# Attention with FP4 feed-forward on one core: one matrix for queries and keys, the second norm on ScalarE, a quarter of the maximum subtraction on GpSimd

## The chip, the core and the metric

One core of a Trainium2 chip. The time is that of the device for one launch, in microseconds (us); below it stands as the median of several runs. The profile comes from one execution with the hardware profiler.

## What is computed

One transformer layer over x of 2048 rows of 128 columns, all float32:

```
n = layernorm(x);  q = n Wq' + bq;  k = n Wk' + bk;  v = n Wv' + bv
s = q k'                                   (2048 x 2048, one head)
t = 0.5 + 0.2 sigmoid(s) + 0.15 tanh(s) + 0.1 relu(s)
x = x + (softmax(t) v) Wo' + bo
m = layernorm(x)
h = silu(F(m) F(w_gate)') * (F(m) F(w_up)')   (352 columns)
x = x + F(h) F(w_down)'
```

F rounds each block of 16 values to the FP4 grid, scaled by the block's largest magnitude.

## The kernel before

Rows are handled in 16 tiles of 128, all of x stays on the chip. Each engine has its own queue, an order written out by hand, and semaphores between them; nothing else sets the order.

**Start.** SP's queue loads x in four chunks of four tiles, then three bias columns, bo and the feed-forward weights; ScalarE's queue loads Wk, Wq, Wo, Wv. Per pair of tiles VectorE takes the statistics (`statistics`), GpSimd the power -0.5 (`inverse_deviations`), VectorE or ScalarE normalises (`normalize`; ScalarE the pairs in `NORM_ACT`, for which VectorE's `shift` makes the bias). TensorE transposes four tiles into a bank (`row_transposes`), ScalarE copies it to `xnT` (`evacuate_rows`). `projection("k" or "q", g)` makes a group of 512 columns of keys or queries; ScalarE adds the bias and rounds to float16 (`evacuate_projection`), VectorE takes what was lost (`remainder`), so that scores come from three float16 products (`scores_half`, one call for 1024 keys, L1344). Values are made with Wv and Wo as one matrix (`value_weights`, `value_rows`); `value_bias_columns`, `value_bias` and `output_bias` put bv through Wo into `bo_rows`. `idle_products` are products with the identity that nothing reads. The feed-forward weights are rounded by VectorE, ScalarE and GpSimd together and transposed (`gate_up_transposes`, `down_transposes`).

**Attention of tile i.** ScalarE takes tanh of half the scores, tanh, and relu (`half_score_tanh`, `score_tanh`, `rectify`, each per half of the keys). VectorE adds (`tanh_sum`, L822), then adds relu and keeps the running maximum (`theta`, L835), then subtracts the maximum from all 2048 columns (`below_maximum`, L842; of tile 15 by quarters, L847). TensorE transposes a quarter of the keys into a bank (`transposes(i, g)`, L1351), ScalarE takes the exponential (`exponential`, L485), TensorE multiplies with the values (`values(i, g)`, L1363), whose last column is the denominator. VectorE: `inverse_denominator`, `residual`, `statistics2`, `aggregate2`, `variance_eps2`; GpSimd `inverse_deviation` (L331); VectorE `normalize2` (L876).

**Feed-forward.** A step n quantises the 128 normalised columns of one tile together with the 352 hidden ones of the tile two before (`STEPS`; at the end they part: step 15 has hidden 13, 16 the rows of 15, 17 and 18 hidden 14 and 15). VectorE `row_maxima`, `row_scales` (L907), `row_inverses`; GpSimd `scaled_rows` (L336); ScalarE `magnitudes`; VectorE `round_up`, `round_off`; GpSimd `fp4_rows` (L344). Steps 16 and 18 (`LATE`) have both products on VectorE (L930, L938). TensorE `ffn_transposes`, ScalarE `evacuate_ffn`, TensorE `gate`, `up` and `down`; ScalarE `half_tanh`, VectorE `gate_tanh`, `times_up`, `result`; SP stores the tile.

A wait of TensorE's that the change touches:

```
def transposes(i, g, b):
    claim(b, s_exp[g], i + 1)
    pe.wait_ge(s_below, below_count(i, g))
```

## Time and profile before

| | us |
|---|---|
| median of 3 runs (lowest, highest) | 207.02 (206.89, 207.2) |
| the profiled execution | 207.02 |
| its span, first to last instruction | 205.0 |
| TensorE busy in the span | 196.7 |
| VectorE busy | 188.8 |
| ScalarE busy | 162.7 |
| GpSimd busy | 68.6 |

In the rows PE is TensorE's products, PEld its weight loads, DVE VectorE, ACT ScalarE, POOL GpSimd; a q behind a name is an engine's queue. Times are in us unless marked ns. Successive instructions of an engine overlap a little, so their durations add up to somewhat more than the distance of their starts; products of TensorE overlap most (a product of 128 x 128 in float32 shows as two of 275 ns that start 0.11 us apart).

### The profile page before, as it was taken

What the parts mean: (1) busy time and instruction counts of PE and PEld (TensorE: products, weight loads), DVE (VectorE), ACT (ScalarE), POOL (GpSimd) and SP (SyncE); (2) the same over time, 40 slices, a digit from 0 to 9 for tenths busy, and PEclk for the clock granted to TensorE, in tenths of its full rate; (3) what the DMA queues carried; (4) which work ended last, traced back from release to release, by engine and by line L of the source; (5) the groups of instructions that cost most, each with busy time, mean ns of one, the idle gap of its engine ahead of it and who ended that gap; (6) DMA issues with size and microseconds to landing.
All of it is one profiled execution on the core that took longest, in us unless ns stands there. A gap on an engine that the chain in (4) does not pass through costs nothing.

```text
span 205.0 us, 4039 instructions
## 1 busy us (share of the span) xinstructions
PE 196.7 (96%) x1370; PEld 159.1 (78%) x1370; DVE 188.8 (92%) x436; ACT 162.7 (79%) x244; POOL 68.6 (33%) x89
## 2 busy tenths in 40 slices
PE   7899989999999999999999999999999999999794
PEld 7845668687888887787878888878787879897683
DVE  0999999999999999999999999999999999989781
ACT  2179999999999998989898998889997898543220
POOL 1553555014273405050414112513231543244310
PEclk9999999999999999999999999999999999999999
DMA  5700000000000000000000000000000000000000
GB/s 144 220 11 2 3 0 0 5 0 0 3 0 0 2 3 0 0 17 1 14 0 16 2 0 16 13 0 16 0 13 3 3 0 16 0 13 26 23 18 26
DMA packets 4921, 3.21 MB, mean 16 GB/s; under 512 B 870, under 2 KB 4390, under 8 KB 4902
## 3 DMA queue, kind: packets, MB, share of 16 engines
q1 hardware_dynamic: 4326, 2.71, 4.6%
q10 hardware_dynamic: 576, 0.26, 0.5%
q8 instruction: 11, 0.18, 0.4%
q14 instruction: 8, 0.07, 0.1%
HBM read 1.92 MB, written 1.05 MB: 14 GB/s over the span
## 4 chain that ended last, share of the span: by engine, by line
PE 76%; DVE 14%; issue 3%; ACT 3%; DMA 2%; POOL 1%; DVEq 0%; ACTq 0%; POOLq 0%
PE ps L1363 25%; PE ps L1344 19%; PE ps L1351 13%; PE ps L1392 5%; PE ps L1374 4%; PE ps L1382 3%; PE ps L1402 3%; DMA x_sb<-in_L_attn_x_dram 2%; PE ps L1287 2%; DVE xn L747 1%; DVE ub L835 1%; DVE stats L729 1%; DVE qsc L899 1%; PE ps L1308 1%; ACT ps L479 1%
## 5 line engine op out<-in xcount | busy, mean ns | idle before, releaser
L1363 PE MATMUL ps<-vo,probT 128*128 128x129 f32 x512 | 67.7, 275 | 0.0
L1363 PEld LDWEIGHTS ps<-vo,probT 128*128 128x128 f32 x512 | 63.5, 192 | 4.0 <-issue 0.7
L485 ACT ACTIVATE probT<-ps 128x512 f32<-128x512 f32 x64 | 38.1, 609 | 7.8 <-PE ps L1351 7.3
L822 DVE SCALAR_TENSOR_TENSOR th<-th 128x1024 f32<-128x1024 f32 x32 | 39.0, 1217 | 0.1
L1351 PE MATMUL ps<-ident,ub 128*128 128x128 f32 x256 | 36.8, 273 | 0.3 <-ACT probT L485 0.3
L473 ACT ACTIVATE th<-ps 128x1024 f32<-128x1024 f32 x32 | 33.1, 1036 | 2.1 <-PE ps L1344 2.0
L336 POOL TENSOR_TENSOR qv<-qsrc,qsc 128x480 f32<-128x480 f32 (+2 forms) x17 | 16.4, 965 | 54.9 <-DVE qsc L913 54.9
L1351 PEld LDWEIGHTS ps<-ident,ub 128*128 128x128 f32 x256 | 30.0, 141 | 4.9 <-issue 0.5
L479 ACT ACTIVATE ps<-ps 128x1024 f32<-128x1024 f32 x32 | 33.6, 1050 | 0.0
L476 ACT ACTIVATE th<-ps 128x1024 f32<-128x1024 f32 x32 | 33.3, 1042 | 0.0
L331 POOL TENSOR_TENSOR rs<-ve,minus_half 128x1 f32<-128x1 f32 x16 | 14.0, 877 | 31.1 <-DVE ve L869 31.1
L344 POOL TENSOR_TENSOR qdst<-qv,qsc 128x480 f32<-128x480 f32 (+2 forms) x17 | 16.4, 967 | 22.7 <-DVE qv L924 22.7
L835 DVE CUSTOM_DVE_ANT_0 ub<-ps,th,rmax 128x1024 f32<-128x1024 f32 x16 | 20.4, 1278 | 0.2
L835 DVE CUSTOM_DVE_ANT_0 ub<-ps,th 128x1024 f32<-128x1024 f32 x16 | 19.4, 1213 | 0.4 <-ACT ps L479 0.2
L1344 PE MATMUL ps<-kT_hi,qT_hi 128*128 128x512 f16 x64 | 19.1, 379 | 0.7 <-DVE rmax L835 0.7
L842 DVE TENSOR_SCALAR ub<-ub,rmax 128x2048 f32<-128x2048 f32 x15 | 19.2, 1280 | 0.1
L1344 PE MATMUL ps<-kT_hi,qT_lo 128*128 128x512 f16 x64 | 19.0, 379 | 0.0
L1344 PE MATMUL ps<-kT_lo,qT_hi 128*128 128x512 f16 x64 | 19.0, 379 | 0.0
L1411 PE MATMUL ps<-ident 128*128 128x128 f32 x104 | 15.4, 309 | 1.5 <-POOL ident L287 1.5
L1411 PEld LDWEIGHTS ps<-ident 128*128 128x128 f32 x104 | 14.8, 224 | 1.9 <-POOL ident L287 1.5
L518 ACT COPY ffT<-ps 128x512 f32<-128x512 f32 (+2 forms) x19 | 10.1, 534 | 7.5 <-PE ps L1402 7.5
L508 ACT ACTIVATE qm<-qv 128x480 f32<-128x480 f32 (+2 forms) x19 | 10.3, 541 | 6.4 <-POOL qv L336 3.4
(96 smaller groups left out, 290.5 us busy)
## 6 DMA issues: line engine op xcount, KB each, us to landing
x_sb<-in_L_attn_x_dram SPq DMA_DIRECT2D x4, 256.0 KB, 4.9
out_dram<-xbo SPq DMA_DIRECT2D x16, 64.0 KB, 1.7
wgu_in<-in_L_ffn_w_gate_dram SPq DMA_DIRECT2D x1, 176.0 KB
wgu_in<-in_L_ffn_w_up_dram SPq DMA_DIRECT2D x1, 176.0 KB
wd_in<-in_L_ffn_w_down_dram SPq DMA_DIRECT2D x1, 176.0 KB, 5.8
w_in<-in_L_attn_Wk_dram ACTq DMA_DIRECT2D x1, 64.0 KB, 3.9
w_in<-in_L_attn_Wq_dram ACTq DMA_DIRECT2D x1, 64.0 KB, 4.7
w_in<-in_L_attn_Wo_dram ACTq DMA_DIRECT2D x1, 64.0 KB, 5.0
```

The source lines that it names most:

```text
L336: nc.gpsimd.tensor_tensor(blocks(qv[:, n % 2, c]), blocks(qsrc[:, n % 2, c]), over(scales_of(n)[:, 2, :]), ALU.mult).then_inc(s_v, 1)
L473: nc.scalar.activation(th1[:, i % 2, half(h)], scores[h], ACT.Tanh, scale=0.5)
L476: nc.scalar.activation(th2[:, i % 2, half(h)], scores[h], ACT.Tanh).then_inc(s_tanh[h], 1)
L479: nc.scalar.activation(scores[h], scores[h], ACT.Relu).then_inc(s_relu[h], 1)
L485: nc.scalar.activation(probT[:, i % 2, bank_cols(g)], ps[:, b, :], ACT.Exp, scale=0.1).then_inc(s_exp[g], 1)
L822: nc.vector.scalar_tensor_tensor(out=t, in0=th2[:, i % 2, half(h)], scalar=1.5, in1=t, op0=ALU.mult, op1=ALU.add).then_inc(s_sum[h], 1)
L835: nc.vector.tensor_tensor_reduce(out=ub[:, i % 2, half(h)], in0=scores[h], in1=th1[:, i % 2, half(h)], scale=1.0, scalar=start, op0=ALU.ad ...
L842: nc.vector.tensor_scalar(t, t, rmax[:, i % 2, 1:2], None, ALU.subtract).then_inc(s_below, 1)
L1344: ins = nc.tensor.matmul(scores[h][:, c], q[:, cols], k[:, kc], start=first, stop=last)
L1351: ins = nc.tensor.transpose(ps[:, b, (t % 4) * P:(t % 4 + 1) * P], ub[:, i % 2, t * P:(t + 1) * P], ident[:, :])
L1363: ins = nc.tensor.matmul(ps_pv, probT[:, i % 2, t * P:(t + 1) * P], vo[:, t, 0:VC], start=t == 0, stop=t == NT - 1)
L1411: nc.tensor.matmul(ps[:, b, 0:P], ident[:, :], ident[:, :], start=True, stop=True)
```

## The change

1. **One matrix for queries and keys.** ScalarE takes from every row of Wk, Wq and Wv its mean, the bias counted in (`weight_means`, `centred_weights`); since a normalised row sums to zero, these matrices times (normalised row - 1) give the negative projection with its bias. `weight_product` multiplies the two for keys and queries into `qkT`. Keys become `qkT` times `xnT`; queries are the rows of `xnT` (now less 1) themselves, and GpSimd makes their float16 halves (`query_rows`, `query_remainders`). The query projections go, with their evacuations and remainders, and the three steps of the value bias. Of the weights only Wo is transposed.
2. **Loads.** ScalarE's queue has Wk, bk, Wq, bq, Wo and chunks 2 and 3 of x; SP's has chunks 0 and 1, Wv, bv, bo and the rest.
3. **First norm.** ScalarE normalises six of the eight pairs instead of two.
4. **Second norm on ScalarE.** `normalize2` is an activation with scale and bias; GpSimd makes the bias with two one-column operations (`minus_mean`).
5. **Maximum.** VectorE's `below_maximum_quarters` takes the first three quarters of the keys, GpSimd's `below_maximum_quarter` the last, for tiles 0 to 14; `transposes(i, 3)` waits for GpSimd.
6. **Late steps.** The products of steps 16 and 18 are GpSimd's too.
7. **Order.** All queues are written anew; fewer idle products in the middle (4 for 7).

```diff
-    NORM_ACT = (5, 7)
+    NORM_ACT = (1, 3, 4, 5, 6, 7)
...
-            for c in range(4):
+            for c in range(2):
                 sp.dma_start(x_sb[:, 4 * c:4 * c + 4, :], x_rows[:, 4 * c:4 * c + 4, :]).then_inc(s_xin[c], 16)
-            for n, b in enumerate((bk, bq, bv)):
-                sp.dma_start(bias_col[:, n:n + 1], b.rearrange("(p a) -> p a", a=1)).then_inc(s_bias, 16)
+            sp.dma_start(w_in[:, 2, 0:D], Wv).then_inc(s_w["v"], 16)
+            sp.dma_start(w_in[:, 2, D:D + 1], bv.rearrange("(p a) -> p a", a=1)).then_inc(s_w["v"], 16)
...
+            def query_rows(g):
+
+                pool.wait_ge(s_out["x"], g + 1)
+                nc.gpsimd.tensor_copy(qT_hi[:, bank_cols(g)], xnT[:, bank_cols(g)]).then_inc(s_qhi, 1)
+
+            def query_remainders(g):
+                pool.wait_ge(s_qhi, g + 1)
+                nc.gpsimd.tensor_tensor(qT_lo[:, bank_cols(g)], xnT[:, bank_cols(g)], qT_hi[:, bank_cols(g)],
+                                        ALU.subtract).then_inc(s_rest["q"], 1)
...
+            def below_maximum_quarter(i, g):
+                pool.wait_ge(s_u[1], i + 1)
+                t = ub[:, i % 2, bank_cols(g)]
+                nc.gpsimd.tensor_tensor(t, t, rmax[:, i % 2, 1:2].broadcast_to([P, BANK]),
+                                        ALU.subtract).then_inc(s_below_pool, 1)
...
+            def minus_mean(i):
+
+                pool.wait_ge(s_rs, i + 1)
+                nc.gpsimd.tensor_tensor(shift2[:, 0:1], mv2[:, 0:1], rs2[:, :], ALU.mult).then_inc(s_shift, 1)
+                pool.wait_ge(s_shift, 2 * i + 1)
+                nc.gpsimd.tensor_tensor(shift2[:, 1:2], zero_col[:, :], shift2[:, 0:1],
+                                        ALU.subtract).then_inc(s_shift, 1)
...
             for j in range(6, 10):
+                below_maximum_quarter(j - 2, 3)
                 fp4_rows(j - 4)
+                inverse_deviation(j - 3)
+                minus_mean(j - 3)
                 scaled_rows(j - 3)
-                inverse_deviation(j - 2)
...
-            for n, w in enumerate((Wk, Wq, Wo, Wv)):
-                act.dma_start(w_in[:, n, :], w).then_inc(s_w, 16)
+            for a, (kind, w, bias) in enumerate((("k", Wk, bk), ("q", Wq, bq))):
+                act.dma_start(w_in[:, a, 0:D], w).then_inc(s_w[kind], 16)
+                act.dma_start(w_in[:, a, D:D + 1], bias.rearrange("(p a) -> p a", a=1)).then_inc(s_w[kind], 16)
+            act.dma_start(w_in[:, 3, 0:D], Wo).then_inc(s_w["o"], 16)
+            for c in range(2, 4):
+                act.dma_start(x_sb[:, 4 * c:4 * c + 4, :], x_rows[:, 4 * c:4 * c + 4, :]).then_inc(s_xin[c], 16)
...
+            def weight_means(kind):
+                act.wait_ge(s_w[kind], 32)
+                a = ("k", "q", "v").index(kind)
+                nc.scalar.activation(w_scaled[:, a, 0:D + 1], w_in[:, a, 0:D + 1], ACT.Identity, scale=1.0 / D,
+                                     accum_out=w_mean[:, a:a + 1]).then_inc(s_wmean[kind], 1)
+
+            def centred_weights(kind):
+                act.wait_ge(s_wmean[kind], 1)
+                a = ("k", "q", "v").index(kind)
+                nc.scalar.activation(wc[:, a, :], w_in[:, a, 0:D], ACT.Identity, bias=w_mean[:, a:a + 1],
+                                     scale=-1.0).then_inc(s_wc[kind], 1)
...
+            def normalize2(i):
+                n = step_of_rows(i)
+                act.wait_ge(s_shift, 2 * i + 2)
+
+                wait(act, s_v, last_rows(n) + 1)
+                nc.scalar.activation(qsrc[:, n % 2, 0:D], xbo[:, i, :], ACT.Identity, bias=shift2[:, 1:2],
+                                     scale=rs2[:, :]).then_inc(s_nm, 1)
...
+            weight_means("k")
+            weight_means("q")
+            centred_weights("q")
+            weight_means("v")
+            centred_weights("v")
+            centred_weights("k")
+            normalize(0, 1)
+            evacuate_weights(7)
+            evacuate_product(5)
+            normalize(1, 1)
             evacuate_rows(0, 4)
...
-            def below_maximum(i):
+            def below_maximum_quarters(i):
+
                 dve.wait_ge(s_u[1], i + 1)
-                t = ub[:, i % 2, :]
+                t = ub[:, i % 2, 0:3 * BANK]
                 nc.vector.tensor_scalar(t, t, rmax[:, i % 2, 1:2], None, ALU.subtract).then_inc(s_below, 1)
...
+            def weight_product(b):
+
+                claim(b, s_out["qk"], 1)
+                pe.wait_ge(s_wc["k"], 1)
+                pe.wait_ge(s_wc["q"], 1)
+                nc.tensor.matmul(ps[:, b, 0:D], wc[:, 0, :], wc[:, 1, :], start=True, stop=True).then_inc(s_mm["qk"], 1)
...
             def transposes(i, g, b):
                 claim(b, s_exp[g], i + 1)
-                pe.wait_ge(s_below, below_count(i, g))
+                if g == 3 and i < NT - 1:
+                    pe.wait_ge(s_below_pool, i + 1)
+                else:
+                    pe.wait_ge(s_below, below_count(i, g))
...
+            values(14, 3)
             ffn_transposes(12, 4)
-            values(14, 3)
+            down(9)
             gate(12)
-            transposes(15, 0, 0)
             up(12)
             transposes(15, 1, 1)
             values(15, 0)
...
             values(15, 2)
+            ffn_transposes(13, 4)
             values(15, 3)
-            down(9)
-            ffn_transposes(13, 4)
+            gate(13)
             down(10)
-            gate(13)
             up(13)
```

## Rows read from the trace of the kernel before

**Rows 1.** the page: busy time and chain by engine.

```profile
PE 196.7 (96%) x1370; PEld 159.1 (78%) x1370; DVE 188.8 (92%) x436; ACT 162.7 (79%) x244; POOL 68.6 (33%) x89
...
PE 76%; DVE 14%; issue 3%; ACT 3%; DMA 2%; POOL 1%; DVEq 0%; ACTq 0%; POOLq 0%
```

**Rows 2.** busy time by stage: engine, busy us, (instructions); TensorE's clock, DMA.

```profile
40.00:50.00 10.00, 10.00 (x68) 7.39 (x67) 9.91 (x24) 10.00 (x16) 1.99 (x5) 1.00 0.00 1
...
100.00:110.00 10.00, 10.00 (x74) 8.19 (x74) 9.85 (x22) 8.91 (x14) 2.94 (x3) 1.00 0.03 9
```

**Rows 3.** TensorE's waits, 60 to 182 us: us in total, times, longest.

```profile
PE ps L1351 <- ACT probT L485: 0.3, 1, 0.3
```

**Rows 4.** TensorE in order of time: start us, us, instruction.

```profile
28.44 0.60 PE L1344 MATMUL ps<-kT_hi,qT_hi 128*128 128x512 f16 x2 [0.67 <-DVE rmax L835]
...
98.60 1.04 PE L1351 MATMUL ps<-ident,ub 128*128 128x128 f32 x8
...
108.80 1.04 PE L1351 MATMUL ps<-ident,ub 128*128 128x128 f32 x8
```

**Rows 5.** ScalarE and its queue in order of time, the start.

```profile
2.14 0.45 ACTq L424 DMA_DIRECT2D w_in<-in_L_attn_Wv_dram  x1
...
13.32 0.88 ACT L436 ACTIVATE xn<-x_sb,nmr,rstd 128x128 f32<-128x128 f32 x2 [0.15 <-DVE nmr L740]
...
18.29 1.02 ACT L473 ACTIVATE th<-ps 128x1024 f32<-128x1024 f32 x1 [0.43 <-PE ps L1344]
```

**Rows 6.** DMA issues: KB each, median us from issue to landing.

```profile
x_sb<-in_L_attn_x_dram SPq DMA_DIRECT2D x4, 256.0 KB, 4.9
```

**Rows 7.** groups by line and shape: busy us, mean ns.

```profile
L842 DVE TENSOR_SCALAR ub<-ub,rmax 128x2048 f32<-128x2048 f32 x15 | 19.2, 1280 | 0.1
...
L331 POOL TENSOR_TENSOR rs<-ve,minus_half 128x1 f32<-128x1 f32 x16 | 14.0, 877 | 31.1 <-DVE ve L869 31.1
...
L344 POOL TENSOR_TENSOR qdst<-qv,qsc 128x480 f32<-128x480 f32 x13 | 13.2, 1012 | 16.8 <-DVE qv L924 16.8
...
L876 DVE TENSOR_SCALAR qsrc<-xbo,mv,rs 128x128 f32<-128x128 f32 x16 | 5.6, 352 | 1.1 <-POOL rs L331 1.1
...
L447 ACT ACTIVATE qT_hi<-ps,bias_col 128x512 f16<-128x512 f32 x4 | 2.8, 710 | 0.2 <-PE ps L1287 0.2
...
L430 ACT COPY xnT<-ps 128x512 f32<-128x512 f32 x4 | 2.3, 580 | 0.0
...
L847 DVE TENSOR_SCALAR ub<-ub,rmax 128x512 f32<-128x512 f32 x4 | 1.7, 456 | 0.0
...
L344 POOL TENSOR_TENSOR qdst<-qv,qsc 128x352 f32<-128x352 f32 x2 | 1.6, 786 | 4.1 <-DVE qv L924 4.1
```

**Rows 8.** VectorE in order of time, its first instructions.

```profile
4.72 0.49 DVE L729 BATCH_NORM_STATS2 stats<-x_sb 128x6 f32<-128x128 f32 x2 [4.72 <-DMA x_sb<-in_L_attn_x_dram]
```

**Rows 9.** the chain in order of time, one query projection.

```profile
47.13 0.86 PE ps L1287 x2
```

**Rows 10.** GpSimd in order of time, from 165 us.

```profile
166.88 1.86 POOL L336 TENSOR_TENSOR qv<-qsrc,qsc 128x480 f32<-128x480 f32 x1 [2.64 <-DVE qsc L913]
...
188.28 0.79 POOL L336 TENSOR_TENSOR qv<-qsrc,qsc 128x352 f32<-128x352 f32 x1 [1.38 <-DVE qsc L913]
```

**Rows 11.** VectorE in order of time, from 165 us.

```profile
166.72 1.16 DVE L822 SCALAR_TENSOR_TENSOR th<-th 128x1024 f32<-128x1024 f32 x1
...
182.34 0.17 DVE L851 RECIPROCAL rden<-ps 128x1 f32<-128x1 f32 x1
...
187.46 0.34 DVE L876 TENSOR_SCALAR qsrc<-xbo,mv,rs 128x128 f32<-128x128 f32 x1
...
188.38 0.71 DVE L907 TENSOR_SCALAR qsc<-qsc 128x8 f32<-128x8 f32 x1
...
192.70 0.23 DVE L938 TENSOR_TENSOR qdst<-qv,qsc 128x128 f32<-128x128 f32 x1
...
199.84 0.52 DVE L938 TENSOR_TENSOR qdst<-qv,qsc 128x352 f32<-128x352 f32 x1
```

More of the change, by code:

```diff
@@ L375, in _ @@
-            residual_row(11)
-            residual_row(12)
-            multiply_down()
+            inverse_deviation(0)
+            minus_mean(0)
+            below_maximum_quarter(2, 3)
+            residual_row(10)
+            scaled_rows(0)
+            query_rows(3)
+            inverse_deviation(1)
+            fp4_rows(0)
+            minus_mean(1)
+            below_maximum_quarter(3, 3)
+            for i in range(11, 15):
+                residual_row(i)
             scaled_rows(1)
@@ L1049, in _ @@
[L1049 to L1059 removed]
+            variance_eps2(3)
+            theta(5, 1)
+            below_maximum_quarters(5)
+            row_maxima(3)
@@ L1068, in _ @@
                 aggregate2(j - 2)
-                round_up(j - 3)
-            variance_eps2(7)
-            result(2)
-            round_off(6)
-            normalize2(7)
-            theta(9, 1)
-            row_maxima(7)
-            below_maximum(9)
-            row_scales(7)
-            tanh_sum(10, 0)
-            row_inverses(7)
+                variance_eps2(j - 2)
+                theta(j, 1)
+                below_maximum_quarters(j)
+                row_maxima(j - 2)
+                tanh_sum(j + 1, 0)
@@ L1135, in _ @@
+            row_inverses(9)
+            times_up(8)
+            residual(10)
+            statistics2(10)
+            tanh_sum(12, 1)
+            round_up(9)
+            aggregate2(10)
+            variance_eps2(10)
+            theta(12, 1)
+            round_off(9)
+            tanh_sum(13, 0)
+            result(5)
             theta(13, 0)
+            below_maximum_quarters(12)
             row_maxima(10)
+            inverse_denominator(11)
+            row_scales(10)
+            residual(11)
@@ L1160, in _ @@
             residual(12)
             times_up(10)
+            tanh_sum(14, 1)
             statistics2(12)
+            round_off(11)
+            theta(14, 1)
             aggregate2(12)
-            tanh_sum(14, 1)
+            tanh_sum(15, 0)
             variance_eps2(12)
-            round_up(11)
-            round_off(11)
-            normalize2(12)
-            theta(14, 1)
+            below_maximum_quarters(14)
+            theta(15, 0)
+            result(7)
             row_maxima(12)
-            below_maximum(14)
@@ L1227, in _ @@
             row_inverses(16)
+            gate_tanh(14)
             result(11)
-            scaled_rows(16)
-            gate_tanh(14)
             round_up(15)
@@ L1540, in _ @@
             transposes(10, 1, 5)
-            down(5)
+            down(4)
+            transposes(10, 2, 4)
             values(10, 0)
-            transposes(10, 2, 4)
+            transposes(10, 3, 5)
             values(10, 1)
             ffn_transposes(8, 4)
-            transposes(10, 3, 5)
+            scores_half(12, 1)
             values(10, 2)
             gate(8)
-            scores_half(12, 1)
+            values(10, 3)
             up(8)
-            values(10, 3)
             transposes(11, 0, 4)
```

735 lines of the change are left out of this document (350 added, 385 removed).

## The prediction

> **What bounds the kernel now.** I read the busy line first: TensorE works 96% of the span, VectorE 92%, ScalarE 79%, GpSimd 33% [rows 1]. Two engines are near their limit, so the share alone does not name the bound. The chain says TensorE for 76%, VectorE for 14% [rows 1]. The table by stage parts them: at 100 to 110 us TensorE is busy all 10.00 us, VectorE 9.85, ScalarE 8.91; at 40 to 50 us ScalarE is full too [rows 2]. The waits of 60 to 182 us settle it: TensorE waited 0.3 us in all [rows 3]. One row tile takes 10.2 us there, the distance of two like groups of transposes of neighbouring tiles (98.60 and 108.80 [rows 4]), and that is TensorE's own work. So up to about 182 us an edit is worth what it takes off TensorE, or what it shortens before TensorE is full (at about 28 us) or after the last attention product. VectorE's savings are worth nothing by themselves in the middle. The start and the tail are chains through all engines.
>
> **A. The start, up to the second half of scores of tile 1.** Before, this product waits for VectorE's `theta(0, 1)` and starts at 28.44 [rows 4]. After, ScalarE has more to do first. Its queue issues seven transfers at 0.45 us each where it had four, the last at 2.14 [rows 5], and then loads its table; both are over before the data land. bq is the fourth of them now, so issued at 2.1; chunks of x took 4.9 us to land (median [rows 6]), so 7.0. Five of six new weight operations lie behind that, about 0.3 each: 8.5. Then its queue holds, up to `half_score_tanh(0, 0)`: six normalised pairs (0.88 a pair, 0.8 with the overlap of successive instructions), eight evacuations 512 wide, `evacuate_values(0)` among them (0.58 each, 0.5 with overlap) and three small ones of 0.2 [rows 5, 7]: 4.8 + 4.0 + 0.6 = 9.4, so 17.9, and 0.4 of waits for TensorE, 18.3. Before it is 18.29 [rows 5]: nothing won or lost. Chunk 2 of x is now the sixth transfer of ScalarE's queue, issued at about 3.1; at 4.9 to landing it is there at 8.0. VectorE, which starts at 4.72 [rows 8] and takes 0.8 per pair of statistics, needs it at 8.0, and `normalize(0, 0)` is queued behind it. A landing 0.8 late moves the whole start by 0.8, since ScalarE's third pair needs what VectorE does next.
> From 18.3 on, the queues of ScalarE and VectorE are both full before. Removed before `theta(0, 1)`: of query group 0 and 1, an evacuation each on ScalarE (0.71 [rows 7]) and a remainder each on VectorE, and VectorE's bias work. The evacuation of group 0 was in the part already counted; that of group 1 was 0.6 of the queue that follows. `gate_up_magnitudes` stays ahead of it in both. Sum: 28.44 - 0.6 = 27.8. Bounds: -0.6 and +0.2 (the late chunk). I take -0.6: the landing row reaches the need. GpSimd's casts of the queries lie behind ScalarE's rows and are due only at the first scores (16.9); a 512-wide operation costs about 1.06 by the slope of its 352 and 480 wide rows, 0.79 and 1.01 [rows 7].
>
> **B. TensorE's work from there to 60 us.** Gone: the query projections of groups 2 and 3, 0.86 each [rows 9], 1.7 us. The gate transposes (four of 0.11) move ahead of the 28 us point, 0.3. That is 2.0, and with A 2.6, if no other engine holds TensorE back. The bound of the other side is ScalarE, full there before [rows 2]. It loses two query evacuations (2 x 0.6) and an earlier 0.4 (`down_magnitudes`), gains three `normalize2` (3 x 0.4): 0.4 net. With the 0.3 by which I have it ahead at the first exponential after A, and 0.5 for the little it still waited there, 1.2. So A and B together are between 1.2 and 2.6. I take **1.8**, a little under the middle's upper side, since a product is not needed the moment it is made. `scores_half(i)` also waits for `theta(i - 1)`, and VectorE is lighter here by 0.27 and 0.35 a tile (below) and two remainders.
>
> **C. The steady tiles.** TensorE's 10.2 us are unchanged: **0**. What hides the rest: VectorE loses `normalize2` (0.35 [rows 7], 0.26 with the overlap) and a quarter of `below_maximum`. 2048 columns take 1.280 and 512 take 0.456, so 0.536 per thousand and 1.005 for 1536: 0.27 less [rows 7]. Together 0.53, so its 9.85 of 10.2 become 9.3. ScalarE gains `normalize2` on 128 columns, 0.4 in the queue: 8.9 to 9.3 of 10.2. GpSimd gains 1.06 (the quarter) and `minus_mean`, two one-column operations. No row of it shows such a multiplication; the slope of its wide rows leaves 0.2 at zero columns, the power on one column took 0.88 with its waits [rows 7]: between 0.4 and 1.8 for the two, I take 0.45. So 2.9 to 4.4 of 10.2. All three stay under TensorE. As to the new waits: `transposes(i, 3)` now waits for GpSimd. Its queue has `scaled_rows` before the quarter, whose scales come some 3 us after `theta(i, 1)`, then 1.0 and 1.06: 5.4 us after. TensorE does `transposes(i, 3)` 4.2 us of its own work after `transposes(i, 0)`, and begins that one some 5 us after the theta: due at 9 to 10. It is met with 4 us left. Queued behind the waiting quarter are `fp4_rows` and the next power; the first is needed by transposes two tiles back and has a like margin. Where `minus_mean` and the hop to ScalarE come in, `normalize2` lies 1 us later in a chain that has almost two tiles.
> One thing speaks against C. GpSimd's 480-wide product took 1.86 instead of 1.01 where VectorE's `tanh_sum` had begun 0.16 before it, and VectorE's scales of eight columns, less work than the 0.35 of `normalize2` on 128, took 0.71 while a GpSimd product that began 0.1 before them ran [rows 10, 11]: the later one stands still until the first is done. The Trainium skill (SBUF — State Buffer, "SBUF: two separate sides") states this as an exclusive lock on a port pair, held for the whole instruction, taken by VectorE's two-port modes and by its operations on two SBUF inputs; by that rule, this case's rows agree, and the new GpSimd work could block VectorE for as long as it runs. GpSimd gets 1.5 us more per tile; VectorE's room is 0.9. If under 0.9 of the 1.5 falls on a waiting VectorE, nothing moves. Were all of it to fall there, each tile would grow by 0.6 and fifteen by 9 us. I take under half, since `theta` and the products of the gate read PSUM and this `tanh_sum` took 1.16 [rows 11] while GpSimd stood still.
>
> **D. The tail.** Before, the last product of tile 15 ends at 182.3 and VectorE takes its denominator at 182.34 [rows 11]. After, `down(9)` (0.67) and `ffn_transposes(13)` (0.44) stand before that product, so it comes 1.1 later for the same start of the stretch, but `gate(13)` follows at once instead of after both and `down(10)`. With the durations of the rows: denominator 183.2, `gate_tanh(13)` 184.5, variance 185.2, power 185.9, `minus_mean` 186.4, `normalize2(15)` on ScalarE until 186.9, where VectorE's began at 187.46 [rows 11]. `scaled_rows(15)` begins at 186.9 instead of 188.28 [rows 10]. The last rows' FP4 values then come out of GpSimd at 191.3, where VectorE had them at 192.93 (192.70 + 0.23 [rows 11]): 1.6 earlier. Against that the last hidden step's `scaled_rows` and `fp4_rows` move from VectorE (0.52 each [rows 11]) to GpSimd (0.79 each for 352 columns [rows 7]) with two more hops of 0.05: 0.6 to 0.7. Net **-1.0**. Bounds: where the order wins nothing, the moved operations alone cost 0.45 + 0.15 + 0.35 + 0.65 = +1.6; where `down(9)` and the transposes fit in gaps, -2.0.
>
> **The sum.** -1.8 + 0 - 1.0 = -2.8 on the profiled execution's 207.02 (205.0 and 2.0 around it), which is also the median of the three runs: **204.2 us**.
>
> **The rivals.** (1) TensorE is never held back: -2.6 and -1.9 in the tail, 202.5. For it: VectorE's room. Against: ScalarE full at 40 to 50 us. (2) The start and the middle win nothing (a late chunk of x, ScalarE's fuller queue), only the tail does: 206.0. (3) Slower: VectorE and GpSimd block each other. It decides from 0.9 us of blocked VectorE per tile on; at 1.15, a quarter above that, fifteen tiles grow by 0.25 each, +3.8, less the 2.8: 208.0. For it: the two stalls [rows 10, 11]. Against: VectorE was busy 9.85 of 10.2 and still never the bound beside 2.9 us of GpSimd work [rows 2]. (4) The tail's order wins nothing and the hops cost 1.6, with A and B as forecast: 206.8, no measurable change.
>
> **How the numbers follow.** 0.2% is 0.4 us, about what a measurement of this kernel can tell from no change. Forecast 0.47 (203.2 to 205.4), rival 1 0.17, rival 2 0.10, rival 3 0.19, rival 4 0.07. Faster takes the forecast and rivals 1 and 2: 0.74; the same 0.07; slower 0.19. The range of 202.2 to 207.4 leaves out the worst of rival 3 and the best of rival 1.
>
> **What would show it.** The second scores of tile 1 start near 27.8; no query projections; TensorE's waits from 60 us on stay under 1 us and a tile keeps 10.2 us (more, with VectorE over 9.9 of 10, is rival 3); VectorE at 93 in a hundred or less; from the denominator of tile 15 to the end of the span 2.1 us less than the 22.7 of before (205.0 less 182.34), the 1.1 of moved work among them. Wrong would be: chunk 2 landing after 8.8, TensorE waiting for GpSimd's quarter, or more than 22 us from that denominator to the end.

## The result, and the profile after

The changed kernel takes 213.94 us (median of 4 runs, 213.67 to 214.84), the kernel before 206.95 (206.85 to 207.2) beside it: ratio 1.034, 95% interval 1.031 to 1.038. It is 7.0 us slower, where 2.8 faster was predicted. The profiled execution's span is 212.1 us, before it was 205.0.

The page after, busy time and chain by engine (answers to [rows 1]):

```profile
PE 196.6 (93%) x1354; PEld 158.4 (75%) x1354; DVE 188.1 (89%) x406; ACT 172.0 (81%) x274; POOL 105.0 (49%) x150
...
PE 49%; DVE 9%; issue 6%; POOL 5%; ACT 1%; POOLq 0%; DVEq 0%; ACTq 0%
```

TensorE's busy time is the same to 0.1 us, in a span that is 7.1 longer: its idle time has grown by as much as the span. GpSimd went from 68.6 to 105.0. Where the idle time lies is read from the table by stage (columns: window, its length, then busy us and instructions of TensorE, its weight loads, VectorE, ScalarE, GpSimd; granted clock, DMA). After:

```profile
0.00:30.00 30.00, 23.01 (x125) 17.02 (x126) 21.52 (x68) 22.09 (x45) 18.41 (x34) 0.94 0.26 65
30.00:60.00 30.00, 27.23 (x187) 20.92 (x186) 28.65 (x44) 26.41 (x39) 16.24 (x23) 0.94 0.00 1
60.00:90.00 30.00, 28.68 (x201) 22.57 (x200) 29.38 (x58) 27.95 (x45) 16.98 (x23) 1.00 0.01 1
90.00:180.00 90.00, 90.00 (x651) 74.24 (x650) 86.21 (x178) 83.20 (x124) 40.50 (x53) 1.00 0.03 7
```

The same stages before:

```profile
0.00:30.00 30.00, 26.42 (x145) 18.83 (x146) 24.32 (x79) 20.43 (x32) 13.79 (x25) 1.00 0.23 65
30.00:60.00 30.00, 29.95 (x211) 23.30 (x211) 29.62 (x59) 29.56 (x44) 10.84 (x17) 1.00 0.01 1
60.00:90.00 30.00, 29.75 (x214) 23.99 (x212) 29.60 (x63) 26.94 (x42) 9.21 (x12) 1.00 0.00 1
90.00:180.00 90.00, 90.00 (x665) 75.47 (x664) 87.15 (x189) 78.99 (x114) 28.04 (x28) 1.00 0.03 7
```

TensorE idles 3.4 us more than before in the first 30, 2.7 more from 30 to 60, 1.1 more from 60 to 90, and not at all from 90 to 180. The denominators say the same: tile 4's begins at 84.37 for 76.61 (7.8 later), tile 7's at 114.69 for 107.12 (7.6). The loss is complete by tile 4. So three things are to be looked at: the start, the first tiles, and why TensorE's busy time didn't fall.

The start. VectorE and ScalarE after, in order of time (answer to [rows 5, 8]; start us, us, instruction, [idle before <- what ended it]), then the DMA issues (answer to [rows 6]):

```profile
10.63 0.49 DVE L837 BATCH_NORM_STATS2 stats<-x_sb 128x6 f32<-128x128 f32 x2 [2.35 <-DMA x_sb<-in_L_attn_x_dram]
```

```profile
8.06 0.31 ACT L502 ACTIVATE w_scaled<-w_in 128x129 f32<-128x129 f32 x1 [1.86 <-DMA w_in<-in_L_attn_bq_dram]
...
9.22 0.69 ACT L508 ACTIVATE wc<-w_in,w_mean 128x128 f32<-128x128 f32 x2
```

```profile
x_sb<-in_L_attn_x_dram SPq DMA_DIRECT2D x2, 256.0 KB, 4.3
x_sb<-in_L_attn_x_dram ACTq DMA_DIRECT2D x2, 256.0 KB, 8.3
```

VectorE waits 2.35 us for chunk 2 of x, whose transfer is now on ScalarE's queue (8.3 us from issue to landing, the median of chunks 2 and 3): it is there at 10.6, where 8.0 was reckoned. bq lands at 8.1, so the weight operations end at 9.8, where 8.5 was reckoned.

The first tiles. VectorE and GpSimd from 27 to 36 us (the answer to [rows 10, 11], from another place):

```profile
28.13 3.10 DVE L916 SCALAR_TENSOR_TENSOR th<-th 128x1024 f32<-128x1024 f32 x1 [0.20 <-ACT th L556]
31.36 1.28 DVE L929 CUSTOM_DVE_ANT_0 ub<-ps,th,rmax 128x1024 f32<-128x1024 f32 x1
...
32.68 1.90 DVE L937 TENSOR_SCALAR ub<-ub,rmax 128x1536 f32<-128x1536 f32 x1
34.50 1.47 DVE L916 SCALAR_TENSOR_TENSOR th<-th 128x1024 f32<-128x1024 f32 x1
```

```profile
27.42 0.86 POOL L304 TENSOR_TENSOR xbo<-x_sb,bo_rows 128x128 f32<-128x128 f32 x2
28.24 0.78 POOL L331 TENSOR_TENSOR wd_q<-wd_in,wd_s 128x352 f32<-128x352 f32 x1
28.98 1.16 POOL L313 TENSOR_TENSOR qT_lo<-xnT,qT_hi 128x512 f16<-128x512 f32 x1
32.73 1.04 POOL L342 TENSOR_TENSOR ub<-ub,rmax 128x512 f32<-128x512 f32 x1 [2.59 <-DVE rmax L929]
33.73 1.17 POOL L304 TENSOR_TENSOR xbo<-x_sb,bo_rows 128x128 f32<-128x128 f32 x1
```

`tanh_sum(0, 1)` took 3.10 us, its like elsewhere 1.22. It began at 28.13, in a run of GpSimd operations without a gap that ended at 30.14: 1.9 us standing still, and it got in between none of them. Then theta(0, 1) releases VectorE's three quarters (32.68) and GpSimd's quarter (32.73) at once; the 1536 columns take 1.90 instead of 1.02. That is so in tiles 0, 2 and 3; in tile 4 (1.98) it is the last query remainder that begins 0.01 behind it. From tile 5 on it takes 1.02, but for tile 12 (1.40), where GpSimd's quarter had begun 0.46 before it.

TensorE in the same stretch (answer to [rows 4], where the second scores of tile 1 began at 28.44 with 0.60 for a pair):

```profile
32.71 1.03 PE L1393 MATMUL ps<-kT_hi,qT_hi 128*128 128x512 f16 x2 [2.02 <-DVE rmax L929]
33.53 1.06 PE L1393 MATMUL ps<-kT_lo,qT_hi 128*128 128x512 f16 x2
```

It idled 2.02 us for that theta and then ran at half the granted clock (the window of 33 to 36 us has 0.50, the 1.2 GHz level): the next pairs come 0.82 and 0.86 behind, where it is 0.43 at full clock. An earlier stretch at half clock lies at 12 to 16 us (the window of 12 to 15 us has 0.53), behind an idle TensorE from 11 to 12 us. Products at half clock stay busy longer, which hides the removed work in the busy time.

TensorE's waits from 60 us on (answer to [rows 3]: 0.3 before), 1.3 in all where under 1 was forecast, and the groups that answer to [rows 7]:

```profile
PE ps L1403 <- DVE ga L970: 0.9, 1, 0.9
PE ps L1426 <- ACT ffT L606: 0.4, 1, 0.4
```

```profile
L916 DVE SCALAR_TENSOR_TENSOR th<-th 128x1024 f32<-128x1024 f32 x32 | 41.9, 1308 | 0.4 <-ACT th L556 0.4
...
L937 DVE TENSOR_SCALAR ub<-ub,rmax 128x1536 f32<-128x1536 f32 x15 | 19.2, 1277 | 0.4
L370 POOL TENSOR_TENSOR qdst<-qv,qsc 128x480 f32<-128x480 f32 x13 | 18.6, 1428 | 21.1 <-DVE qv L1013 21.1
...
L342 POOL TENSOR_TENSOR ub<-ub,rmax 128x512 f32<-128x512 f32 x15 | 15.6, 1039 | 3.2 <-DVE rmax L929 3.1
...
L354 POOL TENSOR_TENSOR shift<-mv,rs 128x1 f32<-128x1 f32 x16 | 3.0, 190 | 1.2
```

A quarter less of the columns (1536 for 2048) has won VectorE nothing: 1277 ns for 1280. GpSimd is held up as well: its `fp4_rows` of 480 columns takes 1428 ns for 1012, since in six tiles (five of them from 76 to 118 us) it begins 0.15 us behind a `tanh_sum` and takes 1.92.

### The profile page after: what moved, and what is told of

Its sections match the earlier page's. It is cut to its first block, busy times and chain, and to the rows that moved or that the text cites. A ratio compares the mean times of both kernels' runs of the same rounds, so it can differ in the third digit from the quotient of the medians.

```text
span 212.1 us, 4088 instructions
## 1 busy us (share of the span) xinstructions
PE 196.6 (93%) x1354; PEld 158.4 (75%) x1354; DVE 188.1 (89%) x406; ACT 172.0 (81%) x274; POOL 105.0 (49%) x150
## 3 DMA queue, kind: packets, MB, share of 16 engines
HBM read 1.92 MB, written 1.05 MB: 14 GB/s over the span
## 4 chain that ended last, share of the span: by engine, by line
PE 49%; DVE 9%; issue 6%; POOL 5%; ACT 1%; POOLq 0%; DVEq 0%; ACTq 0%
PE ps L1415 15%; PE ps L1393 12%; PE ps L1403 7%; PE ps L1444 4%; PE ps L1426 4%; PE ps L1434 3%; PE ps L1454 3%; POOL qdst L370 2%; DVE ub L929 2%; PE ps L1463 1%; DVE th L916 1%; POOL qv L362 1%; ACT ffT L606 1%; DVE qv L1007 1%; DVE qsrc L979 1%
## 5 line engine op out<-in xcount | busy, mean ns | idle before, releaser
L916 DVE SCALAR_TENSOR_TENSOR th<-th 128x1024 f32<-128x1024 f32 x32 | 41.9, 1308 | 0.4 <-ACT th L556 0.4
L1403 PE MATMUL ps<-ident,ub 128*128 128x128 f32 x256 | 37.5, 275 | 1.2 <-DVE ga L970 0.9
L362 POOL TENSOR_TENSOR qv<-qsrc,qsc 128x480 f32<-128x480 f32 (+2 forms) x19 | 18.2, 956 | 35.3 <-DVE qsc L1002 35.3
L370 POOL TENSOR_TENSOR qdst<-qv,qsc 128x480 f32<-128x480 f32 (+2 forms) x19 | 22.1, 1165 | 26.3 <-DVE qv L1013 26.3
L1403 PEld LDWEIGHTS ps<-ident,ub 128*128 128x128 f32 x256 | 30.6, 143 | 5.6 <-DVE ga L970 1.8
L349 POOL TENSOR_TENSOR rs<-ve,minus_half 128x1 f32<-128x1 f32 x16 | 12.2, 760 | 17.6 <-DVE ve L966 17.6
L937 DVE TENSOR_SCALAR ub<-ub,rmax 128x1536 f32<-128x1536 f32 x15 | 19.2, 1277 | 0.4
L342 POOL TENSOR_TENSOR ub<-ub,rmax 128x512 f32<-128x512 f32 x15 | 15.6, 1039 | 3.2 <-DVE rmax L929 3.1
L1463 PE MATMUL ps<-ident 128*128 128x128 f32 x98 | 14.2, 302 | 1.5 <-POOL ident L286 1.5
L1463 PEld LDWEIGHTS ps<-ident 128*128 128x128 f32 x98 | 13.5, 217 | 2.0 <-POOL ident L286 1.5
```

Source lines behind the costliest of these rows:

```text
L362: nc.gpsimd.tensor_tensor(blocks(qv[:, n % 2, c]), blocks(qsrc[:, n % 2, c]), over(scales_of(n)[:, 2, :]), ALU.mult).then_inc(s_v, 1)
L370: nc.gpsimd.tensor_tensor(blocks(qdst[:, n % 2, c]), blocks(qv[:, n % 2, c]), over(scales_of(n)[:, 1, :]), ALU.mult).then_inc(s_xhq, 1)
L916: nc.vector.scalar_tensor_tensor(out=t, in0=th2[:, i % 2, half(h)], scalar=1.5, in1=t, op0=ALU.mult, op1=ALU.add).then_inc(s_sum[h], 1)
L1403: ins = nc.tensor.transpose(ps[:, b, (t % 4) * P:(t % 4 + 1) * P], ub[:, i % 2, t * P:(t + 1) * P], ident[:, :])
L1463: nc.tensor.matmul(ps[:, b, 0:P], ident[:, :], ident[:, :], start=True, stop=True)
```

## The experiments

In all of them "before" is the unchanged kernel, run beside on the same chip (medians 206.8 to 206.95). Below, "start" means the beginning of the second scores of tile 1 (before 28.44, after 32.71), and D0, D4, D15 the beginnings of the denominators of these tiles (before 38.57, 76.61, 182.34; after 44.87, 84.37, 191.14). D15 has 1.1 us of moved work in front of it in every variant of the changed kernel. One distance helps to read the profiles: the first scores begin at 16.80 before and at 20.01 after, and from there to the end of the span it is 188.2 and 192.1 us. So 3.2 of the 7.1 us stand before the first scores and 3.9 behind them.

**x on SyncE's queue.** The changed kernel with all four chunks of x issued as before:

```
-            for c in range(2):
+            for c in range(4):
                 sp.dma_start(x_sb[:, 4 * c:4 * c + 4, :], ...)
...
-            for c in range(2, 4):
-                act.dma_start(x_sb[:, 4 * c:4 * c + 4, :], ...)
```

> Changed kernel with all four chunks of x on SP's queue, ahead of Wv and the rest; ScalarE's queue loads weights only. Late-chunk theory: chunk 2 lands by about 8 us instead of 10.6, VectorE's wait of 2.35 us for it goes, and with it the idle stretch of TensorE at 10.5 to 12.2 and the low clock at 12 to 15.6; the scores (1, 1) start some 2.5 to 3 us sooner than 32.7, the time falls by 2.5 to 3 us to about 211. Rival (GpSimd's blocks on VectorE set the end): the gain is given back by 30 us and the time falls by under 1 us.

Measured 212.35 us, ratio 1.026 (1.023 to 1.030): 1.6 won. In the profile the start and D0 come 2.1 earlier (30.59, 42.73), a rigid shift: the first scores begin at 17.91, and from them to the end it is 192.1 as before the edit. `tanh_sum(0, 1)` keeps its 3.09. That is less than the first theory wanted and more than the rival: the late chunk is a cause, and one of several.

**The queue alone, in the kernel before.** Chunks 2 and 3 of x issued on ScalarE's queue behind its four weights.

> The kernel before with chunks 2 and 3 of x issued from ScalarE's queue behind its four weights instead of from SP's. If the queue they are in makes them late: VectorE waits for chunk 2 before its statistics at 8.4 us, by 1 to 2 us, and the time rises by as much, 208 to 209. If it was the bias loads or the order on SP's queue that made them late in the changed kernel: no change, 207.

Measured 206.89 (10 runs), ratio 1.000 (0.999 to 1.001). The two chunks took 7.0 us to land, but nothing waited for them, since VectorE asks for chunk 2 at 9.5 there and not at 8.3. So the queue by itself costs this kernel nothing; in the changed kernel the chunks lie behind two bias columns as well, and the statistics come earlier. Which of the two counts for how much was not measured.

**GpSimd's early order.** The changed kernel, with operations that are due late put behind the first quarter:

```
             multiply_gate_up(0)
+            divide_down()
+            below_maximum_quarter(0, 3)
             residual_row(3)
             residual_row(4)
-            divide_down()
             query_remainders(2)
-            below_maximum_quarter(0, 3)
```

> Changed kernel with two residual rows and the third query remainder moved behind GpSimd's quarter of tile 0: the same work, later. Block theory: tanh_sum(0, 1), 3.10 us beside a run of GpSimd operations, comes near 1.3; scores (1, 1) start 1.5 to 1.9 us sooner and the low clock of 32.8 to 36.2 goes, worth 1.7 more: 3 us in all, about 211. Rival: the moved work blocks VectorE later just as long, under 0.5 us of gain.

Measured 212.97, ratio 1.030 (1.026 to 1.034): 1.0 won, where 3 was expected, and the interval overlaps that of the changed kernel. `tanh_sum(0, 1)` is back at its usual length:

```profile
29.50 1.23 DVE L916 SCALAR_TENSOR_TENSOR th<-th 128x1024 f32<-128x1024 f32 x1 [0.20 <-ACT th L556]
```

It would have begun earlier, but in this profile chunk 2 landed 0.3 later still (10.96) and the half clock of the start lasted until 18.6 us for 15.6, so that the first scores came at 21.36. The edit touches neither. From the first scores to the end it is 189.8 us, 2.3 less than in the changed kernel. With both edits:

> Changed kernel with both edits: x in four chunks on SP's queue, and two residual rows and the third query remainder of GpSimd behind its quarter of tile 0. The profile of the first edit alone still had tanh_sum(0, 1) at 3.09 us, the second alone had it at 1.23. If the two causes add: scores (1, 1) near 28.7, as in the kernel before, and the time 2.1 + 1.9 under the changed kernel, 209.5 to 210. If they share a cause: 211 to 212.

Measured 210.60, ratio 1.017 (1.014 to 1.021); start 28.91, D0 40.69, D4 80.08. Against the first experiment the order is worth 1.75 (and the intervals are apart). So by the start only 0.5 is lost against before, and 2.1 at D0, 3.5 at D4.

**More idle products.** The changed kernel with TensorE kept busy (28 for 19 and 7 more at the beginning, 13 for 4 ahead of the second scores of tile 1).

> Changed kernel with more idle products of TensorE: 9 more ahead of the weight product, 7 behind the weight transposes, 9 more ahead of the scores (1, 1). Nothing else moves. Clock theory: the granted clock stays at full in both stretches where it was half, and the time falls by 1.7 to 3 us. Rival (the half clock lies under waits for other engines): no change, within 0.5 us.

Measured 213.19, ratio 1.030 (1.029 to 1.032): 0.75 won, less than the 1.7 to 3 expected, and the interval overlaps that of the changed kernel. The clock is now 1.00 throughout. The first scores come no earlier (19.94); from them to the end it is 191.5 us, 0.6 less. The pair at 32.64 takes 0.60, and the next comes 0.44 behind:

```profile
32.64 0.60 PE L1393 MATMUL ps<-kT_hi,qT_hi 128*128 128x512 f16 x2
33.08 0.59 PE L1393 MATMUL ps<-kT_lo,qT_hi 128*128 128x512 f16 x2
```

**The quarter taken back.** The changed kernel with all 2048 columns on VectorE in every tile.

> Changed kernel with VectorE subtracting the maximum from all 2048 columns again, GpSimd's quarter gone. If the quarter is what makes it slow (my rival 3): 2 to 4 us faster, about 211. If it costs only in tiles 0 to 3, where both engines are released by the same theta and VectorE's instruction took 1.90 us instead of 1.02: each of those gains 0.6, up to 2 us in all, less where TensorE does not wait. If VectorE's relief was needed: slower than the changed kernel.

Measured 212.74 (211.57 to 214.04), ratio 1.029 (1.023 to 1.035): 1.2 won, if that, since its runs reach up to those of the changed kernel. The scatter goes with the clock: the two executions with a mean granted clock of 0.999 took 211.6, the two with 0.983 took 213.8 and 214.0. `tanh_sum(0, 1)` is still 3.10. The same on top of the better order (and of the rows moved behind, below):

> The same version (209.5 us) with VectorE taking all 2048 columns of every tile and no quarter on GpSimd. If the quarter is the main cause of what is left: 207.5 or less. If VectorE's total work sets the time (0.27 us a tile more on it, none of it hidden): 210 or more. By the prediction's step C, in which both were hidden: the same as 209.5.

Measured 211.54, ratio 1.021 (1.018 to 1.024), against 209.49 with the quarter on GpSimd: 2.0 more, as the theory of VectorE's total work wanted. The profile does not bear that theory out. `tanh_sum(0, 1)` is back at 3.10:

```profile
28.86 3.10 DVE L919 SCALAR_TENSOR_TENSOR th<-th 128x1024 f32<-128x1024 f32 x1 [0.20 <-ACT th L559]
```

Without the quarter's wait in its queue GpSimd runs the residual rows and the remainder early, straight beside `tanh_sum(0, 1)`. But the 2.0 us arise elsewhere: the first scores already come 2.2 later (20.72 for 18.52), before anything that the edit touches. TensorE had waited 3.09 us ahead of the weight product (1.27 in the other) and then ran at half the granted clock. The windows of 12 to 18 us, this run and the version of 209.49:

```profile
12.00:18.00 6.00, 5.68 (x15) 2.96 (x14) 4.49 (x15) 5.18 (x13) 4.42 (x7) 0.50 0.01 1
```

```profile
12.00:18.00 6.00, 5.33 (x23) 2.87 (x24) 4.92 (x13) 5.94 (x15) 4.55 (x8) 1.00 0.00 1
```

From the first scores to the end both take 189.2 us. So this run neither shows that the quarter helps nor that it hurts: in this profile the collisions it removes and the long `tanh_sum` it brings back weigh about the same.

**The quarter alone, in the kernel before.** GpSimd takes it in tiles 0 to 14, as soon as theta is done; all else stays.

```
-                t = ub[:, i % 2, :]
+                t = ub[:, i % 2, 0:3 * BANK]
...
+            def below_maximum_pool(i):
+                pool.wait_ge(s_u[1], i + 1)
+                t = ub[:, i % 2, bank_cols(3)]
+                nc.gpsimd.tensor_tensor(t, t, rmax[...], ALU.subtract)
```

> The kernel before, with one part of the change alone: GpSimd takes the last quarter of the maximum in tiles 0 to 14, VectorE the other three quarters; everything else and its order stay. By the prediction's step C this costs nothing and wins nothing: 206.9, within 0.4. Theory one: the quarter collides with VectorE's three quarters, both released by one theta, in the tiles in which GpSimd already waits for it (1.9 us instead of 1.0): 0.9 us a collision. With collisions in the first five tiles alone: 208 to 211; in all fifteen: above 212.

Measured 213.42, ratio 1.032 (1.031 to 1.034): **6.5 us lost by this part alone**, the collision standing in 13 of 15 tiles. The group of this kernel, then one collision on VectorE and on GpSimd:

```profile
L861 DVE TENSOR_SCALAR ub<-ub,rmax 128x1536 f32<-128x1536 f32 x15 | 24.8, 1654 | 0.1
```

```profile
36.29 1.90 DVE L861 TENSOR_SCALAR ub<-ub,rmax 128x1536 f32<-128x1536 f32 x1
```

```profile
36.34 1.04 POOL L337 TENSOR_TENSOR ub<-ub,rmax 128x512 f32<-128x512 f32 x1 [0.17 <-DVE rmax L854]
```

1536 columns now take longer than 2048 did (1654 for 1280 ns). VectorE was busy 87.15 of 90 us from 90 to 180, which is 9.9 of 10.2 us a tile, so 0.37 more fills it: tiles 7 and 8 now lie 10.47 us apart (95.14 to 105.61), and D4 comes 2.8 later, D15 6.4. A part is not the collision: VectorE also waits 3.0 us in all for GpSimd's power between 30 and 185 us, 1.1 before, with the quarter ahead of it in GpSimd's queue.

**The quarter after VectorE's three.** The same kernel with one wait changed (and tile 13's quarter one place later in GpSimd's queue):

```
-                pool.wait_ge(s_u[1], i + 1)
+                pool.wait_ge(s_below, i + 1)
```

> The kernel before with the last quarter of the maximum on GpSimd (213.4 us when both engines were released by the same theta), but GpSimd's quarter now waits until VectorE's three quarters are done; VectorE by then has begun tanh_sum. Collision theory: VectorE's 1536 columns take 1.02 us again in place of 1.65, and the mean of tanh_sum stays near 1.22, since it now begins first: 206.5 to 208.5. Rival (GpSimd's additional work costs whenever it runs, or the later quarter makes TensorE wait for transposes(i, 3)): 211 or more, with the added time in tanh_sum or in waits of TensorE.

Measured 210.63, ratio 1.018 (1.016 to 1.020), 2.8 won. The expectation was half right. The 1536 columns take 1016 ns, as a collision theory wants, but `tanh_sum` now takes 1370 for 1217: in this order `row_maxima` stands between, `tanh_sum` begins 0.5 after the quarter and is blocked instead. The block moved on to the next operation. How the 3.7 us that are left divide between it and the waits for GpSimd (2.1 for the power) was not settled. In the changed kernel and in the best version so far:

> The changed kernel (213.9 us) with that one wait added: GpSimd's quarter waits for VectorE's three. Its VectorE operation of 1536 columns took 1.90 in four of the first six tiles and 1.28 on average. Collision theory: 1.02 everywhere, and 1.5 to 3 us off: 211 to 212.5. Rival: the early tiles are set by the late chunk of x and the blocked tanh_sum alone, within 0.6 of 213.9.

Measured 212.07, ratio 1.025 (1.024 to 1.027): 1.9 won, as the collision theory wanted. The 1536 columns take 1.02 in tiles 0 to 3; tile 4 keeps its 1.98, which the remainder makes.

> The version with x on SyncE's queue, the early GpSimd order and the rows moved behind (209.5 us), with the same wait added. Collision theory: three or four collisions of 0.9 us go, 207 to 208.5. Rival: the collisions are no longer on the path there, 209.1 to 209.9; or GpSimd's quarter now holds back its scaled rows and it is slower than 209.9.

Measured 208.75, ratio 1.008 (1.005 to 1.012): 0.7 won against 209.49 (the two intervals overlap a little). Its 1536 columns take 1029 ns. Here too the clock scatters the runs: the three executions at a mean granted clock of 1.00 took 207.7 to 208.35, the three below it 209.15 to 209.6. At 1.00 the version of 209.49 took 209.1 to 209.5, so with full clock in both the medians are 1.6 apart.

**GpSimd's rows moved behind.** The version with both first edits, with residual rows 12 to 15 and the last remainder moved from 55 to 66 us into later tiles.

> The same base (210.6 us), with residual rows 12 to 15 and the remainder of query group 3 moved from 55 to 66 us on GpSimd into the tiles behind, one a tile. Theory one: the 1.98 us of below_maximum_quarters at 64.0 and the chain through GpSimd from 63 to 75 go; tiles 2 to 4 win 0.8 to 1.5 us, 209.1 to 209.8, unless the remainder then blocks a theta's successor elsewhere. Theory two: those tiles are held by the norm's hops, and it stays within 0.4 of 210.6.

Measured 209.49, ratio 1.013 (1.011 to 1.015): 1.1 won, and it is 210.60 that it stands against. The intervals overlap, and the two profiled executions, both at full clock, took 209.52 and 209.74, so the 1.1 is not sure. TensorE's idle time between 60 and 90 us went from 0.48 to 0.15.

**The norm back on VectorE.** The rival theory for the first tiles was the longer chain of the second norm (power, `minus_mean`, hop, norm).

> The kernel with x on SyncE's queue and the early GpSimd order (210.6 us), with the second norm of every tile back on VectorE (one tensor_scalar ahead of row_maxima) and minus_mean left out of GpSimd. Theory one (early GpSimd work blocks VectorE) expects little: 209.9 to 211.2, since minus_mean is only 0.4 us a tile and VectorE gains 0.3 us. Theory two (the longer chain power, minus_mean, hop to ScalarE, norm, holds back tiles 2 to 4) expects 1.5 us or more off: 209 or less, with the denominator of tile 4 at 78.5 or earlier instead of 79.9 or so.

Measured 212.74, ratio 1.028 (1.026 to 1.030): 2.1 slower than 210.60. Neither theory had expected that. The one of the longer chain falls; moving the norm to ScalarE is a part that gains. D1 to D4 come 0.5 to 1.3 later, and 0.6 more is lost in the tail: in the first tiles VectorE's work sets the time.

**VectorE takes the early quarters.** VectorE does all four quarters in tiles 0 to 3, first on top of both first edits and the idle products, then on top of the rows moved behind.

> The same two edits, more idle products of TensorE, and VectorE alone subtracting the maximum in tiles 0 to 3 (GpSimd's quarter from tile 4 on). Block theory: each of the first theta's followers falls from 1.90 us to 1.29 on VectorE; first exponential 0.6 sooner, and TensorE never at half clock. 208 to 209. Rival: from tile 0 on ScalarE's order holds TensorE back and the time stays with the two edits' own, 210.

Measured 210.61, ratio 1.018 (1.015 to 1.020). The first scores come 1.1 later (19.17 for 18.06; the idle products at the beginning may be the reason), `tanh_sum(0, 1)` is back at 3.09, since GpSimd's early rows no longer stand behind the quarter, and from the start to D0 it was 0.8 shorter (11.0 for 11.8): a draw.

> The version with rows and remainder moved behind (the run above), and VectorE taking all 2048 columns in tiles 0 to 3. Theory one: collisions of tiles 0 to 3 (0.9 us each in three tiles, against 0.27 us that VectorE's longer operation costs in four) go: 1 to 1.6 us less than the run above, 207.8 to 208.8. Rival: the early tiles are bound by VectorE's total work, then the two even out and it is within 0.4 of the run above.

Measured 210.22, ratio 1.017 (1.015 to 1.020): 0.7 slower than 209.49, with intervals that overlap a little. Again `tanh_sum(0, 1)` took 3.10, so neither run tests the collisions by themselves. Taking the quarter off GpSimd brought no gain. Nor did it to spread GpSimd's rows and casts over the tiles (with x on SyncE's queue, the idle products and those early quarters on VectorE):

> x on SP's queue, more idle products, early quarters on VectorE, and GpSimd's queue thinned: residual rows one per tile, the casts and remainders of query groups 1 to 3 each a few tiles ahead of their first scores instead of all by 70 us. Block theory: VectorE's tanh_sum stays under 1.3 us on the mean of the first tiles, the chain through GpSimd at 66 to 79 us goes, TensorE's waits after 30 us fall under 1 us, time 205.5 to 207. Rival (the number of operations of GpSimd costs, not their place; or the new orders of VectorE and ScalarE do): 209 or more.

Measured 212.77, ratio 1.029 (1.026 to 1.030): the rows met other VectorE operations (a `tanh_sum` of 2.68 at 35.97), and a query remainder came too late for tile 12 (TensorE waited 0.9).

**What is left.** The biases bk and bq ahead of Wk and Wq, then also the early rows and the third remainder later, with tile 0's quarter on VectorE:

> The best version so far (208.75 us), with the two bias columns bk and bq issued ahead of Wk and Wq on ScalarE's queue. If the late bq holds ScalarE's queue, which is full from there to the first scores: bq's operations begin 1 to 1.5 us earlier, the first scores at 17.2 instead of 18.4, and the whole 0.8 to 1.4 us shorter: 207.4 to 208.0. If something else holds the start (Wk itself landing late, VectorE's statistics and GpSimd's powers), within 0.4 of 208.75.

Measured 208.66, ratio 1.010 (1.007 to 1.012), no gain. Now it is Wq that ScalarE waits for, until 8.24; the start of its operations did not move.

> The run above, and GpSimd's residual rows 3 to 10 and the remainder of query group 2 moved behind the first tiles; VectorE takes all four quarters of tile 0. If the block of GpSimd on tanh_sum is what is left of the first tiles: tanh_sum of tile 1 takes 1.2 instead of 2.0 and the whole is 0.8 to 1.6 us shorter than the run above, 206.0 to 207.0. If the blocks only move to other VectorE operations: within 0.5 of the run above.

Measured 208.69, ratio 1.010 (1.008 to 1.011). The `tanh_sum` of tile 1 fell from 2.11 to 1.22 us and D0 to D4 came 1.0 to 1.3 earlier, but by D5 only 0.3 of that was left. None of these versions beats the kernel before.

## Why the prediction was wrong

**Step A failed twice.** It put chunk 2's landing at 8.0 from a 4.9 us row of SyncE's queue, with "a landing 0.8 late moves the whole start by 0.8". The rule was right and the size wrong: 8.3 us on the other queue, 10.6, and the start went 2.1 us with it. The prediction had said that over 8.8 would be wrong. bq landed at 8.1 for 7.0, and ScalarE's weight operations ended 1.3 late; a start that is late by this much is left after all repairs (first scores at 18.4 for 16.8 before). The second failure: "GpSimd's casts of the queries lie behind ScalarE's rows and are due only at the first scores" asked only when GpSimd's results are due, and not what VectorE does meanwhile. The added casts and remainders filled GpSimd until 30.1 us, and `tanh_sum(0, 1)`, ahead of the very theta at which step A ends, took 3.1 us. Start: 32.71 for the forecast 27.8.

**Step B's work is gone, its time is not.** TensorE's work did shrink: in the profiles of the versions of 209.49 and 208.75 us, at full clock throughout, its busy time is 195.5 and 194.42 for 196.66 before, 1.2 to 2.2 less where 2.0 was reckoned. But in the second it idles 3.7 us more than before: 2.2 more in the first 30 us and 1.7 from 30 to 60. The step took ScalarE as the only bound of the other side. The bound was VectorE, blocked; the norm put back on it cost 2.1, of which 1.25 stood by D4.

**Step C was right where it was worked out, and that was the wrong place.** From 90 us on a tile keeps 10.2 us and TensorE is full, as forecast. `minus_mean` is 0.38 a tile (2 x 190 ns) for 0.45, the quarter 1.04 for 1.06. In that order GpSimd's quarter comes 4 us after VectorE's three, behind `scaled_rows`, and falls beside theta, which reads PSUM and keeps its length. VectorE and GpSimd after, the quarters of tile 7 and the theta of tile 8:

```profile
98.87 1.02 DVE L937 TENSOR_SCALAR ub<-ub,rmax 128x1536 f32<-128x1536 f32 x1
...
102.80 1.22 DVE L929 CUSTOM_DVE_ANT_0 ub<-ps,th 128x1024 f32<-128x1024 f32 x1
```

```profile
103.09 1.04 POOL L342 TENSOR_TENSOR ub<-ub,rmax 128x512 f32<-128x512 f32 x1
```

What failed is its price of -0.27 for VectorE wherever GpSimd waits for the quarter already: in tiles 0, 2 and 3, where both start together. The step named the stall and rival 3 named the mechanism, slower by mutual blocking; but it was priced as an average over fifteen tiles, "under half", against a room of 0.9 us a tile. It happens by position: from tile 5 on only 0.4 in tile 12, but 0.9 to 1.9 us at a time in four of the first five, where there is no room. The row that spoke against it, 9.85 us of VectorE beside 2.9 us of GpSimd work, was taken at a steady tile too (and is of a window of 10.00 us, not 10.2; 87.15 of 90.00 us gives 9.9 a tile, so the room was a little under 0.9). In the same step 3, 1.0 and 1.06 add up to 5.1 and not 5.4, which decides nothing.

In the cited section of the Trainium skill (SBUF — State Buffer, "SBUF: two separate sides") the pair goes to whichever of the two starts first, for a whole instruction. By that rule this case's 1.90 us are GpSimd's 1.04 and the 0.9 left to VectorE, and the trace agrees with a block that lasts a whole instruction. Who wins cannot be read from the recorded starts: at 32.68 against 32.73, and 36.29 against 36.34, VectorE stands in the trace 0.05 us earlier and was the one that waited, and `tanh_sum(0, 1)`, recorded at 28.13, also stood behind GpSimd operations recorded at 28.24 and 28.98.

**Step D nearly held.** From tile 15's denominator to the end it took 20.96 for 22.66, 1.7 less where 2.1 was forecast, 0.6 net of the moved work where 1.0 was. The steps came as reckoned: GpSimd's scaled rows at 3.9 us behind the denominator (3.7), the FP4 values of the last rows at 8.3 (8.1; before 10.6):

```profile
191.14 0.16 DVE L946 RECIPROCAL rden<-ps 128x1 f32<-128x1 f32 x1
```

```profile
195.03 0.79 POOL L362 TENSOR_TENSOR qv<-qsrc,qsc 128x352 f32<-128x352 f32 x1 [0.55 <-DVE qsc L1002]
...
199.00 0.41 POOL L370 TENSOR_TENSOR qdst<-qv,qsc 128x128 f32<-128x128 f32 x1 [0.40 <-DVE qv L1013]
```

2.3 were won there, and 0.6 of them given back in the last hidden steps, as priced.

**The balance**, in steps of medians that follow each other: transfers back on SyncE's queue 1.6; GpSimd's first rows and casts away from `tanh_sum(0, 1)` 1.75; later rows and the last remainder 1.1; the quarter behind VectorE's three 0.7. Together 5.2 of the 7.0; the first two are clear of the noise, the last two are so only together. Part of the rest, 1.8, is the clock: the three executions of the last version that kept it full have their median at 207.84, not 208.75. In its profiled execution (208.35 us, full clock) all that is left stands ahead of the first scores: they come 1.6 later than before (18.41 for 16.80), and from there to the end it takes 188.1 us, as before (188.2), the tail paying for the moved work and what the first tiles still lose. Why the start stays late was not settled: with the biases issued first ScalarE did not start earlier. The last run shortened the first tiles by 1.0 without moving the end.

## What to carry to other kernels

Work moved to GpSimd is priced by what VectorE runs at that moment, so look up, tile by tile and first in the ramp, what else the same semaphore releases: a shared release turned a gain of 0.27 us into a loss of 0.37 a tile (1536 columns in 1654 ns for 2048 in 1280). A removal of work from the bound engine counts only once the engines that feed it are ahead. And a landing time is read from a row of the same queue with the same transfers in front, or it goes into the range with its full width.

## What the runs showed of the hardware

- A VectorE operation on two SBUF inputs (`tanh_sum`, 1.22 us) stood through several back-to-back GpSimd operations (3.10 us). It does not always wait for the end of the run: without the quarter (211.54 us) it got in behind the remainder, and the residual row that followed at 30.84 took 1.44 us, where it takes 0.45. A small one suffers as well: a scalar operation on 22 columns took 1.60 us beside GpSimd's operations from 19.37 to 21.85, and came through as the next began at 21.82. In the kernel before it took 0.17:

```profile
20.29 1.60 DVE L869 TENSOR_SCALAR wd_s<-wd_s 128x22 f32<-128x22 f32 x1
```

- theta, which reads PSUM, took 1.15 to 1.29 us in every profile, whatever GpSimd did.
- The same 256 KB chunks of x took 3.8 to 5.8 us to land on SyncE's queue (medians of the profiles), 7.0 behind four weights on ScalarE's, and 8.3 and more behind three weights and two bias columns. A bias column of 0.5 KB took 4.6 and 5.9 us, more than the 64 KB weight issued just ahead of it (3.9 and 4.4). With the bias columns issued first they took 3.5 and 5.0, and the weights behind them 5.5 and 6.1.
- An idle stretch of 2.0 us of TensorE was followed by 3 us at half the granted clock; with idle products in the stretch it stayed full, worth 0.6 to 0.75 us. Executions of one kernel differ in this: with the quarter on VectorE 211.6 us at a mean granted clock of 0.999 and 213.9 at 0.983.
